# Two load queues, host-tiled bias rows, fewer idle products and new instruction orders in a two-layer graph network kernel

### Which function is being tuned?

```python
# x: (64, 128, 128); adj: (64, 128, 128), sparse off the diagonal
# L0: continuous-filter layer on the edge lengths adj
offsets = linspace(0, 5, 64); coeff = -0.5 / width**2
g = exp(coeff * (adj[..., None] - offsets)**2)            # b i j 64
h = ssp(einsum('bijg,fg->bijf', g, W1) + b1)              # ssp = softplus - ln 2
Wf = (einsum('bijf,gf->bijg', h, W2) + b2) * adj[..., None]
rf = einsum('bjd,fd->bjf', x, Wa)
y = einsum('bjf,bijf->bif', rf, Wf * adj[..., None])
y = ssp(einsum('bif,df->bid', y, Wd1) + bd1)
x = layernorm(x + einsum('bid,ed->bie', y, Wd2) + bd2)
# L1: graph convolution
A = adj + eye; dinv = A.sum(2) ** -0.5
x = layernorm(x + (dinv[:, :, None] * A * dinv[:, None, :]) @ (x @ weight) + bias)
```

### Which lines change?

The first three loads (the diagonal rows, the first weights, W2 and Wa) are issued by ScalarE's queue and not by SyncE's. The vectors b2 and the bias of the second layer come as 128 equal rows tiled on the host; before, the load read one row for all partitions. The idle products go from 15 to 6 at the start, and between the real ones from 14 to 1. The order of the calls on TensorE, ScalarE and VectorE, two calls on GpSimd, and with them the bank of each stay are new. SyncE reads the verdict before it issues the last store; before, it did so when all stores had landed.

```diff
@@ -31,7 +31,7 @@
 FLAGS = 6
 STEEP = math.exp(40.0)
 
-WARM = 15
+WARM = 6
 
 
 Chunk = namedtuple("Chunk", "kind g n")
@@ -64,19 +64,18 @@
 
 
 STAYS = [
-    ["E0", "W11", "look100", "look101", "W31", "Y2", "bad"],
-    ["deg0", "proj0", "wgc", "turnd0", "E1", "turnd1", "E2", "X11", "W41", "W50", "t1_2", "t3_3"],
-    ["X00", "proj1", "W40", "R20"],
-    ["X01", "starts0", "deg1", "wp", "bdp", "lrf00", "look011", "look010", "X21", "lrf01", "lrf11", "look111", "W51",
-     "t1_3"],
-    ["W00", "X10", "starts1", "W21", "X30", "Y1", "t3_0", "R10", "t3_2"],
-    ["W01", "look001", "look000", "X20", "look110", "turnl0", "E3", "X31", "turnl1", "E4", "X41", "R01", "X51", "t3_1"],
-    ["W10", "Y0", "t1_0", "lrf10", "E5", "t1_1", "X50", "R30"],
-    ["W20", "W30", "X40", "R00", "Y3"],
+    ["E0", "proj1", "turnd0", "look000", "W11", "lrf11", "Y1", "t1_3", "bad"],
+    ["deg0", "wgc", "Y0", "R01", "W50", "t3_3"],
+    ["X00", "starts0", "starts1", "X11", "look100", "W21", "X30", "lrf10", "R00", "R10"],
+    ["X01", "bdp", "X20", "turnl0", "X31", "E4", "W41", "W51", "t1_2"],
+    ["proj0", "turnd1", "E1", "look001", "look101", "E3", "turnl1", "X40", "X51", "t3_0", "R30"],
+    ["W01", "X10", "W10", "W30", "t1_0", "W40", "t1_1", "R20"],
+    ["W00", "E2", "lrf00", "look110", "W20", "E5", "Y2", "t3_2"],
+    ["deg1", "wp", "look010", "look011", "lrf01", "X21", "look111", "W31", "X41", "X50", "Y3", "t3_1"],
 ]
 HOME = {stay: (b, n) for b, stays in enumerate(STAYS) for n, stay in enumerate(stays)}
-FIRST_SUM = [(1, 0), (2, 1), (0, 1), (0, 1)]
-LAST_SUM = [(3, 1), (4, 0), (5, 0), (5, 1)]
+FIRST_SUM = [(0, 0), (2, 1), (0, 1), (0, 1)]
+LAST_SUM = [(3, 0), (4, 0), (5, 0), (5, 1)]
 
 
 SPLIT = ["hi", "rest", "mid", "lo"]
@@ -295,24 +294,21 @@
 
         @block.sync
         def _(eng):
-            eng.dma_start(DROW[:, :], diagonal).then_inc(s_diag, 16)
-            eng.dma_start(CF[:, :], first).then_inc(s_first, 16)
             eng.dma_start(A[0][:, :, :], adjT[:, 0:W]).then_inc(s_A[0], 16)
-            eng.dma_start(CW[:, 0:2 * P], weights[:, 0:2 * P]).then_inc(s_w2, 16)
-            eng.dma_start(B2R[:, :], b2.broadcast_to([P, P])).then_inc(s_b2, 16)
+            eng.dma_start(B2R[:, :], b2).then_inc(s_b2, 16)
             eng.dma_start(XT[0][:, :, :], xT[:, 0:W]).then_inc(s_XT[0], 16)
             eng.dma_start(A[1][:, :, :], adjT[:, W:2 * W]).then_inc(s_A[1], 16)
             eng.dma_start(XT[1][:, :, :], xT[:, W:2 * W]).then_inc(s_XT[1], 16)
             eng.dma_start(WD2T, wd2T).then_inc(s_wd2, 16)
             eng.dma_start(CW[:, 2 * P:5 * P], weights[:, 2 * P:5 * P]).then_inc(s_w3, 16)
-            eng.dma_start(BGR[:, :], bg.broadcast_to([P, P])).then_inc(s_bg, 16)
+            eng.dma_start(BGR[:, :], bg).then_inc(s_bg, 16)
             for t in range(TAILS):
+                if t == TAILS - 1:
+                    eng.wait_ge(s_verdict, 1)
+                    flagged = eng.value_load(verdict[0:1, 0:1])
                 eng.wait_ge(dve_tail[t], at(TAIL_DVE, 0, "norm2"))
                 eng.dma_start(out[:, bass.ds(TAIL_GRAPHS[t][0] * P, len(TAIL_GRAPHS[t]) * P)], of(OUT, t)).then_inc(s_out, 16)
             eng.wait_ge(s_out, 16 * TAILS)
-
-            eng.wait_ge(s_verdict, 1)
-            flagged = eng.value_load(verdict[0:1, 0:1])
             with eng.If(flagged != 0):
 
                 eng.sem_inc(dn_begin, 1)
@@ -517,109 +513,102 @@
             for _n in range(WARM):
                 eng.matmul(banks[0][:, :], idle[:, 0:P], idle[:, :], start=True, stop=True)
             spread(0)
-            idles("deg0", 2)
+            idles("deg0", 1)
             degrees(0)
-            idles("X00", 2)
             lin1(0)
+            project(0)
+            bias(0, 1)
             bias(0, 0)
-            bias(0, 1)
+            degrees(1)
+            project(1)
+            centred()
+            bd_product()
+            lin2(0, 1)
+            lin2(0, 0)
+            turn("direct", 1)
+            starts(0)
+            folded()
+            turn("direct", 0)
+            messages(0, 0, 0)
+            spread(1)
+            spread(2)
+            starts(1)
+            look_up(0, 1, 0)
+            look_up(0, 0, 0)
+            look_up(0, 0, 1)
+            lin1(1)
+            look_up(0, 1, 1)
+            bias(1, 1)
+            list_features(0, 0)
             bias(1, 0)
+            list_features(0, 1)
+            look_up(1, 0, 0)
+            look_up(1, 1, 0)
+            lin2(1, 1)
+            lin1(2)
+            messages(1, 1, 0)
+            bias(2, 1)
+            look_up(1, 0, 1)
+            list_features(1, 1)
+            lin2(2, 1)
             bias(2, 0)
-            bias(1, 1)
-            project(0)
-            project(1)
-            lin2(0, 0)
-            lin2(0, 1)
-            starts(0)
-            bias(4, 0)
-            centred()
-            idles("deg1", 1)
-            degrees(1)
-            turn("direct", 0)
-            folded()
-            spread(1)
-            idles("bdp", 1)
-            bd_product()
-            idles("turnd1", 1)
-            turn("direct", 1)
-            idles("E2", 2)
-            spread(2)
-            list_features(0, 0)
-            lin1(1)
-            look_up(0, 0, 1)
-            look_up(0, 1, 1)
-            starts(1)
-            look_up(0, 0, 0)
-            look_up(0, 1, 0)
+            turn("list", 0)
+            look_up(1, 1, 1)
             lin2(1, 0)
...
             bias(5, 0)
-            messages(4, 1, 1)
-            spread(5)
-            messages(4, 0, 1)
             messages(4, 0, 2)
+            residual(1, 0)
+            tail_lin1(1)
+            messages(5, 1, 3)
+            lin2(5, 0)
+            residual(3, 0)
+            tail_lin2(1, 0)
+            tail_lin1(3)
+            messages(5, 0, 2)
+            tail_lin2(3, 0)
+            tail_lin1(2)
             residual(2, 0)
-            tail_lin1(1)
-            tail_out(0)
-            lin1(5)
-            messages(0, 1, 3)
-            residual(1, 0)
-            messages(4, 0, 3)
-            tail_lin2(1, 0)
-            lin2(5, 0)
-            lin2(5, 1)
-            residual(3, 0)
-            messages(5, 0, 2)
             tail_out(1)
-            tail_lin1(2)
-            messages(5, 1, 3)
             tail_lin2(2, 0)
-            tail_lin1(3)
-            tail_lin2(3, 0)
-            idles("bad", 2)
+            tail_out(3)
             count_bad()
             tail_out(2)
-            idles("t3_3", 3)
-            tail_out(3)
 
             eng.wait_ge(s_verdict, 1)
             flagged = eng.value_load(verdict[0:1, 0:1])
@@ -763,97 +752,100 @@
                 eng.wait_ge(s_first, 16)
                 eng.activation(EB, BD1, ACT.Exp, scale=-1.0).then_inc(s_eb, 1)
 
+            eng.dma_start(DROW[:, :], diagonal).then_inc(s_diag, 16)
+            eng.dma_start(CF[:, :], first).then_inc(s_first, 16)
+            eng.dma_start(CW[:, 0:2 * P], weights[:, 0:2 * P]).then_inc(s_w2, 16)
             eng.preload_act_table_set("natural_log_exp_and_others")
-            make_choose()
             exp_bias()
             squares(0)
             negatives(0)
             gauss(0)
             copy_degrees(0)
+            make_choose()
+            exp1(0, 1)
+            negatives(1)
...
@@ -1116,110 +1108,110 @@
             bias_parts()
             rank(0, "top")
             rank(0, "left")
+            rank(1, "top")
             split_direct(0, "hi")
             rank(0, "more")
+            split_direct(1, "hi")
             split_direct(0, "rest")
             counts(0, "found")
+            value(0, "differ")
+            split_direct(1, "rest")
             split_direct(0, "mid")
-            rank(1, "top")
...
             biased(2)
+            norm2(1)
+            sum2(2)
+            stats_of(3, 1)
+            stats_of(2, 1)
+            moments_of(3, 1)
             keep_verdict()
-            support(3)
-            sum2(2)
-            biased(3)
-            stats_of(2, 1)
-            sum2(3)
             moments_of(2, 1)
-            stats_of(3, 1)
-            norm2(1)
-            moments_of(3, 1)
+            norm2(3)
             norm2(2)
-            norm2(3)
 
             eng.wait_ge(s_verdict, 1)
             flagged = eng.value_load(verdict[0:1, 0:1])
@@ -1406,8 +1398,8 @@
             adj_eye(0)
             diag_squares()
             diag_hot(0)
+            mask(1)
             diag_hot(1)
-            mask(1)
             adj_eye(1)
             degree()
             biased_features(0)
@@ -1431,11 +1423,11 @@
     offsets = -np.linspace(0.0, CUTOFF, NG, dtype=np.float32)
     w1T = i["L0_gnn_W1"].T
     shared = {
-        "b2": np.ascontiguousarray(i["L0_gnn_b2"].reshape(1, P)),
+        "b2": np.tile(i["L0_gnn_b2"], (P, 1)),
         "weights": np.ascontiguousarray(np.concatenate([
             i["L0_gnn_W2"].T, i["L0_gnn_Wa"].T, i["L0_gnn_Wd1"].T, i["L1_gnn_weight"], i["L0_gnn_Wd2"]], axis=1)),
```

(227 more changed lines are left out.)

### What did one profiled run look like?

The page is one execution under the profiler, slowest core; times in us unless marked ns, Lnnn a source line. Parts: engine busy times, 40 slices in busy tenths (PEclk is TensorE's granted clock), DMA queues, the critical chain, the costliest instruction groups (busy, mean ns, idle before and its releaser), DMA issues.

```text
span 82.4 us, 1519 instructions; the slowest of 8 cores (80.2 to 82.4 us)
## 1 busy us (share of the span) xinstructions
PE 70.2 (85%) x461; PEld 52.9 (64%) x461; DVE 51.2 (62%) x236; ACT 45.9 (56%) x101; POOL 20.8 (25%) x53
## 2 busy tenths in 40 slices
PE   3999935999889999999999999999889999957100
PEld 1336603996465959999759868799675998724000
DVE  4423059998799867983999330005796679757810
ACT  6041868047878998965538538660664961472400
POOL 7772929000999000000000000053004000271000
PEclk9999999999999999999999999999999999999996
DMA  0869892000000000000000000000000000110040
GB/s 2 89 108 62 151 325 78 0 4 8 0 0 0 0 0 4 0 0 8 0 0 0 0 0 0 8 0 0 0 4 0 0 0 0 69 63 8 0 139 4
DMA packets 2043, 2.34 MB, mean 28 GB/s; under 512 B 232, under 2 KB 1392, under 8 KB 2032
## 3 DMA queue, kind: packets, MB, share of 16 engines
q1 hardware_dynamic: 2032, 2.21, 13.7%
HBM read 1.68 MB, written 0.52 MB: 27 GB/s over the span
## 4 chain that ended last, share of the span: by engine, by line
PE 61%; DVE 12%; DMA 10%; issue 5%; ACT 3%; POOL 2%; SPq 2%; POOLq 0%
PE bank L467 12%; PE bank L450 11%; DMA b_rows<-b 10%; PE bank L435 6%; PE bank L374 5%; PE bank L384 5%; PE bank L488 4%; PE bank L497 3%; DVE ranks L925 3%; DVE left L918 3%; PE bank L507 3%; PE bank L330 2%; PE bank L479 2%; PE bank L441 2%; PE bank L363 1%
## 5 line engine op out<-in xcount | busy, mean ns | idle before, releaser
L1357 POOL TENSOR_TENSOR steepest<-steepest,UE 128x128 f32<-128x128 f32 x8 | 3.7, 465 | 42.4 <-ACT UE L744 42.0
L450 PE MATMUL bank<-later_weights,H 128*128 128x128 f32 x96 | 12.4, 277 | 0.0
L1012 DVE TENSOR_TENSOR Z<-bank,RF 128x512 f32<-128x512 f32 (+1 forms) x10 | 5.8, 581 | 10.1 <-PE bank L450 8.5
L450 PEld LDWEIGHTS bank<-later_weights,H 128*128 128x128 f32 x96 | 11.6, 192 | 0.7 <-issue 0.5
L467 PE MATMUL bank<-hot,Z 128*128 128x128 f32 x80 | 10.8, 276 | 0.5 <-DVE Z L1012 0.5
L467 PEld LDWEIGHTS bank<-hot,Z 128*128 128x128 f32 x80 | 10.2, 192 | 1.1 <-issue 0.7
L687 ACT ACTIVATE EX<-bank,first_weights 128x512 f32<-128x512 f32 x12 | 7.8, 684 | 5.3 <-PE bank L435 5.3
L695 ACT ACTIVATE H<-EX,halfc 128x512 f32<-128x512 f32 x12 | 8.3, 717 | 0.3 <-PE bank L450 0.2
L995 DVE TENSOR_SCALAR hot<-rows,ranks,squareD 128x128 f32<-128x128 f32 x24 | 7.3, 392 | 0.0
L675 ACT ACTIVATE DIFF<-bank,first_weights 128x512 f32<-128x512 f32 x6 | 4.1, 687 | 5.5 <-PE bank L412 2.8
L435 PE MATMUL bank<-G,first_weights 64*128 64x512 f32 x24 | 6.8, 640 | 0.0
(11 more groups left out here) (158 smaller groups left out, 135.0 us busy)
## 6 DMA issues: line engine op xcount, KB each, us to landing
A<-adjT SPq DMA_DIRECT2D x2, 256.0 KB, 7.4
XT<-x_features SPq DMA_DIRECT2D x2, 256.0 KB, 9.0
out_nodes<-OUT SPq DMA_DIRECT2D x1, 256.0 KB, 2.0
later_weights<-weights SPq DMA_DIRECT2D x1, 192.0 KB, 7.2
later_weights<-weights SPq DMA_DIRECT2D x1, 128.0 KB, 6.9
out_nodes<-OUT SPq DMA_DIRECT2D x1, 128.0 KB, 1.8
out_nodes<-OUT SPq DMA_DIRECT2D x2, 64.0 KB, 2.4
first_weights<-first SPq DMA_DIRECT2D x1, 102.0 KB, 2.0
```

The costliest lines, as they stand in the source:

```text
L450: last = eng.matmul(bank(stay)[:, bass.ts(p, P)], H[i][:, bass.ts(p, P)], W2T, start=False, stop=p == SLOTS - 1, skip_group_check=True)
L1012: last = eng.tensor_tensor(into, from_, rf, ALU.mult)
```

### How fast was the old version?

| what | before |
|---|---|
| time, median of 3 runs (lowest to highest) | 88.37 us (84.08 to 88.86) |
| time of the profiled execution | 84.25 us |
| its span, slowest of 8 cores | 82.4 us (80.2 to 82.4) |
| PE busy | 70.2 us (85%) |
| DVE busy | 51.2 us (62%) |
| ACT busy | 45.9 us (56%) |
| POOL busy | 20.8 us (25%) |
| granted TensorE clock, mean per core | 0.974 to 0.991 |

### What did the forecast say?

Bounds: TensorE, busy from about 13 to 70 us, and before that b2's load. Sum: 84.25 - 2.5 (loads) - 1.3 (idle products) + 0.7 (slow TensorE) + 0.4 (end) = 81.6 us; predicted 81.7 us, range 79.0 to 86.0.

### Did it help?

The kernel now needs 4.4% less time.

| what | before | after |
|---|---|---|
| time, median (lowest to highest) | 86.22 us (83.98 to 88.86), 4 runs | 80.43 us (80.01 to 81.4), 4 runs |
| time of the profiled execution | 84.25 us | 81.4 us |
| its span, slowest of 8 cores | 82.4 us (80.2 to 82.4) | 79.6 us (76.3 to 79.6) |
| PE busy on the slowest core | 70.2 us | 68.0 us |
| granted TensorE clock, mean per core | 0.974 to 0.991 | 0.914 to 0.977 |

The ratio after to before is 0.956, 95% interval 0.947 to 0.964: faster. It is nearer to 1 than the two medians say, since the comparison leaves out disturbed executions, 88.86 and 88.37 us before and the profiled one of 81.4 us after, whose core 5 ran 1.1 us longer than any other at a lower clock.

The account below looks back on a forecast made before the run.

Parts of the forecast that it names:

- The loads: At the start: b2, issued about 1.3 us earlier, lands 2 to 3 us sooner, so all that follows starts about 2.5 us earlier.
- The idle products: Where TensorE is the chain, idle products taken out were 0.39, 0.61 and 0.65 us; 1.3 us counted back in all.
- a slow TensorE: At the first real products: with six idle products for fifteen, TensorE will have paused and be slow again; 0.7 us charged.
- the way in which the prediction said it could turn out slower: Start gaps keep TensorE slow into the dense stretch; with one bad wait, 90.5 us; slower by over 2%: chance 0.11.
- The orders: The new orders of calls were taken to be worth nothing that the profile's rows can price.
- The end: Third tail's store is issued before the fourth's though its data come last; one more 0.43 us issue, 0.4 us charged.

### Why was the prediction right in its number and wrong in its reasons?

The prediction was 81.7 us, in a range of 79.0 to 86.0, faster by over 2% with a chance of 0.72; measured were 80.43 us and a ratio of 0.956 (0.947 to 0.964). **The main cause is the new order of the engines' calls, which the prediction priced at nothing.** Unit 1 is the first unit of edges that needs VectorE's ranking; from its spreading on, TensorE is busy almost without a pause until the last message. On core 0, at full clock, this stretch fell from 50.35 to 47.07 us, 3.28 of the 4.2 us by which that core's span fell. With the same new loads and all 29 idle products it was 50.35 us in the old order (83.28 us for the kernel) and 47.38 us in the new one (81.09 us, on another chip), so some 3.0 of the 3.28 us are the order's. With all of the change but the order and the place of the verdict (new loads, fewer idle products) the kernel took 86.46 us.

- **The loads, counted as 2.5 us.** This term failed. b2 landed not 2 to 3 but 6.7 us earlier on the slowest core (4.5 for 11.18 us), yet with the new loads alone the kernel took 83.28 us, a ratio of 0.993 (0.987 to 0.998), some 0.6 us. The prediction took one load as the limit and moved everything behind it by the same amount. Behind it stood the next limits. The first weights, moved to ScalarE's queue, were in flight for 3.5 to 5.8 us and not 1.9 to 2.6, and VectorE works on them before it masks the first adjacency; so the masking began no earlier but at 6.9 to 8.2 us, where it had begun at 4.8 to 7.6. The prediction had counted on all of this starting 2.5 us earlier. Then came the bias parts, which took 3.3 to 3.8 us on every core because they now coincide with GpSimd's work; on the slowest core of the kernel before, where b2 landed last, they had taken 2.0 us. One subtraction took 1.27 us under GpSimd's addition and 0.29 us clear of it. The page "SBUF — State Buffer" of the Trainium skill (section "Who interferes with whom") says that a VectorE instruction with two SBUF inputs contends with a GpSimd instruction that reads SBUF. The trace agrees: this subtraction, with two inputs in SBUF, ends 0.15 us behind the addition beside it. In the new order the loads were worth more, 1 to 2 us: with the old loads put back into the change it took 82.55 us (81.68 to 84.48 us) against the change's 80.43. The likely reason is that the new order needs the second adjacency sooner: on core 0 its masking came at 12.20 us and not at 8.24.

- **The idle products, 1.3 us back against 0.7 us for a slow TensorE.** The sum of the two, 0.6 us, is near the 0.45 us by which the change slowed when all idle products were put back (81.09 against 80.64 us). But that holds in the new order only. In the old one leaving them out cost 3.2 us (86.46 against 83.28): on the slowest core TensorE waited 3.3 us, the granted clock fell in that wait and stood at 0.50 for 8 us, and unit 1 was spread 3 us later. There TensorE was behind with its work: unit 1 followed the ranking in 8.8 to 10.5 us, not in 7.5. In the change TensorE is slow at first too (on core 0 four products of the first unit took 2.08 us, and 1.13 us for the next unit), but unit 1 follows the ranking in 7.6 us on all cores but one. So the way in which the prediction said it could turn out slower is real, at 3 us and not the 9 us that it named. The page "TensorE: Matmul & The Clock Gate" of the Trainium skill (section "Wait — 56ns, not 53.3ns?") gives 426.7 ns from one product of 512 columns to the next at 1.2 GHz. The trace agrees: the idle products of the kernel before began 0.42 to 0.43 us apart over their first 4 us. Their last three began 0.21 to 0.22 us apart; the 0.18 us that the prediction read for them is the mean of their weight loads.

- **The orders, "worth nothing that the rows can price".** This step failed most, and the trace of the kernel before had the rows. The kernel before spread unit 2 2.6 us behind unit 1, since turning the second half's entries shared a bank with unit 1; of that gap the prediction read only 0.61 us, as idle products. The change takes other banks and turns first, and the gap is 0.32 us. With that one hand-over put back into the change the kernel took 83.79 us, 3.15 us more than the change beside it: 1.3 us by the wait itself, on the core at full clock, and the rest by the clock, which fell in the gap or just behind it on the other seven. But it isn't enough alone: with the early turn put into the old order the kernel took 84.39 us, and the stretch fell by only 0.46 us; TensorE then waited 0.83 us for VectorE. So of the 3.28 us some 0.3 are the idle products and 1.3 this hand-over; the remaining 1.7 us no run divides further. Told by TensorE's account the same 3.28 us are 0.75 us less of waiting and 2.5 us less of busy time: 17 products went to places where it waits, or away.

- **The end, charged with 0.4 us for one more store.** The mechanism is there: the last store is issued 0.9 us behind VectorE's last product on core 0, 0.1 us before. What was missed is that the verdict is now read ahead of it: from the last landing to the end of the span it is 0.3 to 0.5 us in place of 0.9 to 1.0 us, on every core. From VectorE's last product to the end 0.5 us came back in the median over the cores; it is 1.0 us on core 0, where the last store also landed sooner. No run tried the place of the verdict alone.

Put together with the loads first, then the order, then the idle products: about 83.9 us (83.28 over its ratio of 0.993), 83.3, 81.1, 80.6 us. The two errors, 1.9 us too much for the loads and 2.6 us too little for the order and the end (2.2 us gained where 0.4 us was charged), nearly cancel, and that is luck. The first two of these times and the last two come from different chips; the change took 80.43 and 80.64 us in its two measurements, but the lowest times of the kernel before, 83.50 and 85.51 us, lie 2 us apart between these two chips, so the split by times is rough. The stretches of cores at full clock don't depend on that. What stays open is how the order's gain outside the hand-over divides between its many moves; none of those was tried alone.

### What carries over to other kernels?

When a load seems to bound the start, look at what each engine does between its landing and the next step on the path: here another load, moved to a second queue, became the limit, and the earlier start moved work under another engine's. In a stretch that one engine fills, read which of its work could lie in its own waits outside, and where two handings-over share one PSUM bank. Idle products and the order belong together: change both and measure both, since here leaving the same products out cost 3.2 us in the old order and gave 0.45 us back in the new one.

### What did the runs show of the hardware that was not expected?

- In one execution of the change the core that ranked first finished last, for its clock fell. Core 5 began its ranking at 9.68 us, the others at 10.36 to 12.06. It came to a gap of TensorE at 14 to 18 us, and then (the windows of core 5 of the change: window, us, busy us and count of PE, PEld, DVE, ACT and POOL, then the granted clock, DMA share, GB/s):

```profile
14.00:16.00 2.00, 0.97 (x9) 0.72 (x8) 2.00 (x17) 0.15 (x1) 1.06 (x2) 1.00 0.00 0
...
20.00:22.00 2.00, 2.00 (x11) 2.00 (x11) 1.67 (x10) 1.51 (x4) 0.00 (x0) 0.50 0.03 8
22.00:24.00 2.00, 2.00 (x7) 1.30 (x8) 2.00 (x10) 1.38 (x3) 0.00 (x0) 0.50 0.00 0
```

  Its stretch to the last message took 49.89 us in place of 47.07, and it ended at 79.6 us, the others at 76.3 to 78.5. The early ranking alone doesn't bring this: in the second profile of the change core 7 ranked first, at 9.57 us, TensorE was busy 1.79 and 1.37 us of the two windows from 14 to 18 us (0.97 and 1.37 us here), the clock stayed at 1.00, and the core ended first, at 76.3 us.
- Reading 128 tiled rows in place of one row for all partitions left the kernel's time where it was (ratio 1.001, 0.993 to 1.008), though the flight fell from 6.3 to 4.1 us in the median of the cores, and from 8.6 to 6.1 us on the slowest.
- The granted clock of the records says 1.00 over the first microseconds of the kernel before, while its first idle products, of 512 columns, start 0.43 us apart, and later ones 0.21 to 0.22 us. With the new loads and fewer idle products in the old order, on core 0, it says 1.00 too, while sixteen products from 13.79 us on take 3.62 us; in the kernel before six of the same kind take 0.83 us. The rate of the products themselves is the better witness there.
